# Mixture of experts on one core: experts on two token tiles side by side in 64-row tiles, third matrix summed over experts in PSUM

**Profiler page.** One profiled execution on the slowest core, in us unless ns is written; L12 is line 12 of the kernel. 1 busy time (PEld: TensorE's weight loads), 2 busy tenths in 40 slices (PEclk: granted clock), 3 DMA queues, 4 the chain that ended last, 5 costly groups with the idle time before them and its releaser, 6 DMA issues.

```text
span 1379.5 us, 26667 instructions
## 1 busy us (share of the span) xinstructions
PE 1081.7 (78%) x9974; PEld 589.3 (43%) x9974; DVE 762.4 (55%) x1151; ACT 676.0 (49%) x891; POOL 171.9 (12%) x160
## 2 busy tenths in 40 slices
PE   7999875595975687877578686468699978989996
PEld 3545463252563253555244455224333323742464
DVE  2003776377767467768448667627745424532255
ACT  2222445576855567756357855447782130033221
POOL 1000012112012112012112102202320000000022
PEclk9777998798888799789789799879799997665798
DMA  2101769630359640249850148930000000000000
GB/s 67 32 2 50 203 192 273 160 123 1 101 161 306 164 145 0 71 137 297 197 177 1 39 104 265 254 94 1 31 1 0 2 2 1 0 0 0 1 16 19
DMA packets 87332, 127.33 MB, mean 92 GB/s; under 512 B 47816, under 2 KB 47816, under 8 KB 87048
## 3 DMA queue, kind: packets, MB, share of 16 engines
q1 hardware_dynamic: 64032, 58.28, 15.8%
q10 hardware_dynamic: 23040, 67.12, 15.8%
q0 software_dynamic: 128, 0.14, 0.0%
HBM read 82.25 MB, written 9.57 MB: 67 GB/s over the span
## 4 chain that ended last, share of the span: by engine, by line
PE 46%; issue 21%; DVE 11%; DMA 11%; ACT 4%; POOL 3%; SPq 2%; DVEq 1%; POOLq 0%; ACTq 0%
DMA big<-zdram 6%; PE bank L1132 5%; PE bank L1287 3%; PE bank L1388 3%; DMA zdram<-stage 3%; PE bank L1099 3%; PE bank L1394 3%; PE bank L1172 3%; PE bank L1035 3%; PE bank L1024 2%; DVE eb L550 2%; PE bank L1144 2%; PE bank L1109 2%; PE bank L1379 2%; PE bank L1053 2%
## 5 line engine op out<-in xcount | busy, mean ns | idle before, releaser
L1196 PE MATMUL bank<-cst,abuf 128*128 128x256 f32 x512 | 138.3, 415 | 28.5 <-DMA abuf<-stage 18.6
L592 DVE BATCH_NORM_STATS2 stats<-hbuf 128x6 f32<-128x512 f32 x128 | 85.4, 688 | 106.8 <-ACT hbuf L930 103.6
L1196 PEld LDWEIGHTS bank<-cst,abuf 128*128 128x128 f32 x512 | 97.6, 202 | 96.7 <-issue 47.0
L1144 PE MATMUL bank<-big,cst 128*128 128x512 f32 x96 | 64.5, 807 | 81.9 <-DMA big<-zdram 80.1
L1172 PE MATMUL bank<-big 128*16 128x64 f32 x4096 | 81.6, 231 | 41.7 <-issue 37.7
L538 DVE TENSOR_SCALAR rb<-xd,tv 128x512 f32<-128x512 f32 x128 | 105.8, 868 | 14.8 <-DVE xd L532 11.5
L399 POOL TENSOR_TENSOR basis<-eb 128x512 f32<-128x512 f32 x32 | 41.3, 1290 | 521.2 <-DVE eb L550 521.2
L856 ACT ACTIVATE eb<-xd,tv 128x512 f32<-128x512 f32 x128 | 85.2, 714 | 35.2 <-POOL basis L405 26.7
L1132 PE MATMUL bank<-cst,abuf 128*64 128x64 f32 x2048 | 83.1, 247 | 20.1 <-DMA abuf<-stage 15.1
L588 DVE COPY stage<-bank 128x512 f32<-128x512 f32 x64 | 44.2, 691 | 94.5 <-DMA zdram<-stage 49.7
L1132 PEld LDWEIGHTS bank<-cst,abuf 128*64 128x64 f32 x2048 | 77.5, 160 | 43.6 <-issue 23.3
(11 more groups left out here) (260 smaller groups left out, 1774.1 us busy)
## 6 DMA issues: line engine op xcount, KB each, us to landing
big<-wspec ACTq DMA_DIRECT2D x96, 512.0 KB, 6.1
big<-wspec SPq DMA_DIRECT2D x32, 512.0 KB, 6.6
abuf<-stage SPq DMA_DIRECT2D x64, 256.0 KB, 3.5
abuf<-stage ACTq DMA_DIRECT2D x64, 256.0 KB, 4.1
zdram<-stage SPq DMA_DIRECT2D x256, 32.0 KB, 4.4
big<-zdram SPq DMA_DIRECT2D x48, 128.0 KB, 5.6
abuf<-toks SPq DMA_DIRECT2D x8, 256.0 KB, 3.8
posb<-pos SPq DMA_DIRECT2D x8, 256.0 KB, 8.3
```

Of the source, the lines that this page charges most:

```text
L592: V.bn_stats(stats[:, q, :], hbuf[:, q % BP, 512 * (q // BP):512 * (q // BP + 1)]).then_inc(o_stats, 1)
L1144: mm(banks[2 + ky % 2][:, :], c("idft_x", lo=P * (ky % 2), n=P), z2[ky // 2], start=True, stop=True).then_inc(i1_mm, 1)
L1196: ins = mm(banks[OB[(2 * pair + hh) % NO]][:, 256 * h:256 * (h + 1)], abuf[:, 2 * xg + h, P * (2 * jj + hh):P * (2 * jj + hh + 1)], c("idf ...
```

**Starting point.**

| what | before |
|---|---|
| median of 3 runs | 1374.88 us (1371.73 to 1382.94) |
| the profiled execution: time | 1381.15 us |
| the profiled execution: span | 1379.5 us |
| PE busy | 1081.7 us (78%) |
| weight loads (PEld) | 589.3 us (43%) |
| VectorE (DVE) busy | 762.4 us (55%) |
| ScalarE (ACT) busy | 676.0 us (49%) |
| GpSimd (POOL) busy | 171.9 us (12%) |
| mean granted TensorE clock | 0.842 |

**Task.**

```python
E, D, H, TOP_K = (6, 64, 64, 2)
ROUTER_H = D // 2
# features = layernorm(h), tokens of 64 channels
rh = relu(features @ router_w1 + router_b1)
expert_logits = softmax(rh @ router_w2 + router_b2, axis=-1)
top_w, top_i = top_k(expert_logits, TOP_K)
routing_weights = softmax(top_w, axis=-1)
h1 = relu(einsum('bsd,edh->bseh', features, expert_w1) + expert_b1)
h2 = relu(einsum('bseh,ehf->bsef', h1, expert_w2) + expert_b2)
expert_out = einsum('bsef,efo->bseo', h2, expert_w3) + expert_b3
sel = take_along_axis(expert_out, top_i[:, :, :, None], axis=2)
return h + sum(sel * routing_weights[..., None], axis=2)
```

**Modification.** Tokens are transposed two tiles at a time, so that the channels of the even tiles lie on partitions 0 to 63 and those of the odd ones on 64 to 127, in five chunks of up to 512 columns (1024 tokens). The first matrix is two matmuls of 64 rows (one for each half), the second four of 64 x 64; afterwards an expert has the even tiles on partitions 0 to 63 and the odd ones on 64 to 127. ScalarE evicts the second matrix of the first eight of 15 units, VectorE that of the others. The gates are transposed, and a matmul with a selector matrix (`sel`, 12 rows by 128 columns) spreads each expert's gates over 128 partitions in a PSUM bank; VectorE multiplies the hidden values by that bank. The third matrix then accumulates over the experts in PSUM, starting with the gates times the bias, and VectorE adds the residual. `gates`, `prod`, GpSimd's additions and the reduction go. GpSimd clears `gpad` once.

```diff
@@ -89,6 +89,10 @@
 ODD_POWERS = [(3, 1), (5, 3), (9, 4), (13, 3)]
 POWER_ROUNDS = 8 + len(ODD_POWERS)
 SCAN_AT = 35
+CHUNKS = [(c, 512 * c, 512 if c < 4 else 256) for c in range(5)]
+UNITS_OF = [(c, k) for c in range(5) for k in range(EP)]
+ACT_UNITS = 8
+GATES_AT = 11
 GA = 4
...
+        gpad = eb[:, :, :].rearrange("p a n -> p (a n)")[:, 0:64 * TILES // 2].rearrange("p (k g e) -> p k g e", g=2, e=32)
         wr1 = sp1[:, 8704:11204]
         lg = wr1[:, 0:216].rearrange("p (t e) -> p t e", e=E)
         pr = wr1[:, 216:432].rearrange("p (t e) -> p t e", e=E)
         gv = wr1[:, 432:432 + 216 * 6].rearrange("p (k t e) -> p k t e", k=6, e=E)
         gs = wr1[:, 1728:1728 + 12 * TILES].rearrange("p (k t) -> p k t", t=TILES)
-        gates = wr1[:, 2200:2200 + TILES * (E + 1)].rearrange("p (t e) -> p t e", e=E + 1)
         rh = [stage[:, 512 * i:512 * (i + 1)] for i in range(3)]
-        NM = EP * TILES // 4
-        ha = hb1[:, 0:512 * NM]
-        hr = [hb1[:, 512 * (NM + i):512 * (NM + i + 1)] for i in range(4)]
-        prod = [x[:, :, :].rearrange("p a n -> p (a n)")[:, 0:4 * (E + 1) * D].rearrange("p (t e d) -> p t e d", t=4, d=D)
-                for x in (eb, rb)]
+        hr = [hb1[:, 13824 + 512 * i:13824 + 512 * (i + 1)] for i in range(4)]
+
+        def hidden(c, e):
+
+            at = 512 * (E * c + e) if c < 4 else 512 * E * 4 + 256 * e
+            return hb1[:, at:at + CHUNKS[c][2]]
...
@@ -423,9 +431,9 @@
                 pool.wait_ge(pch, k + 1)
                 G(w, w, t, ALU.add).then_inc(skip, 1)
 
-            for n in range(9):
-                pool.wait_ge(gated, 4 * (n + 1))
-                G(prod[n % 2][:, :, 1:4, :], prod[n % 2][:, :, 1:4, :], prod[n % 2][:, :, 4:7, :], ALU.add).then_inc(halved, 1)
+            pool.wait_ge(tp_mm, B)
+            pool.wait_ge(skip, 1)
+            nc.gpsimd.memset(gpad, 0.0).then_inc(gates_zero, 1)
 
...
@@ vector engine
-                                        gates[:, i, :].unsqueeze(2).to_broadcast([P, E + 1, D]), ALU.mult).then_inc(gated, 1)
-                if n:
-                    w = w1[:, 4 * n - 4:4 * n, :]
-                    dve.wait_ge(halved, n)
-                    V.tensor_reduce(w, prod[(n - 1) % 2][:, :, 0:4, :].rearrange("p t e d -> p t d e"), axis=AX_X, op=ALU.add
-                                    ).then_inc(reduced, 1)
-                    dve.wait_ge(reduced, n)
-                    V.tensor_tensor(w1t[:, 4 * n - 4:4 * n, :], w, h2[:, 4 * n - 4:4 * n, :], ALU.add).then_inc(res, 1)
+            dve.wait_ge(gates_zero, 1)
+            for g in range(2):
+                ins = V.tensor_tensor(gpad[:, :, g, 0:2 * E], gv[:, 0].rearrange("p (k h) e -> p k (h e)", h=2),
+                                      gv[:, 3].rearrange("p (k h) e -> p k (h e)", h=2), ALU.add)
+            ins.then_inc(gate, 1)
+
+            for u in range(ACT_UNITS, len(UNITS_OF)):
+                ch, k = UNITS_OF[u]
+                for e in range(2):
+                    dve.wait_ge(e2_mm, 2 * u + e + 1)
+                    V.tensor_scalar(hidden(ch, 2 * k + e), banks[2 + e][:, 0:CHUNKS[ch][2]], c("eb2", lo=2 * k + e, n=1), 0.0,
+                                    ALU.add, ALU.max).then_inc(e2_dve, 1)
+            dve.wait_ge(e2_dve, 2 * (len(UNITS_OF) - ACT_UNITS))
+            dve.wait_ge(e2_act, 2 * ACT_UNITS)
+
+            for ch, _, n in CHUNKS:
+                for e in range(E):
+                    dve.wait_ge(gb_mm, E * ch + e + 1)
+                    x = hidden(ch, e)
+                    V.tensor_tensor(x, x, banks[GB[e]][:, 0:n], ALU.mult).then_inc(gated, 1)
+                t = slice(8 * ch, 8 * ch + n // 64)
+                for h in range(2):
+                    dve.wait_ge(e3_mm, 2 * ch + h + 1)
+                    V.tensor_tensor(w1t[:, t, :].rearrange("p (k h) d -> p h k d", h=2)[:, h],
+                                    banks[4 + h][:, 0:n // 2].rearrange("p (k d) -> p k d", d=D),
+                                    h2[:, t, :].rearrange("p (k h) d -> p h k d", h=2)[:, h], ALU.add).then_inc(res, 1)
 
...
@@ scalar engine
+            for ch, at, n in CHUNKS:
+                act.wait_ge(tp2_mm, ch + 1)
+                A(u2t[:, at:at + n], banks[5 + ch % 3][:, 0:n], ACT.Copy).then_inc(tp2_out, 1)
+            for h in range(2):
+                act.wait_ge(rh_mm, 1)
+                A(rh[h], banks[h][:, :], ACT.Relu, bias=c("rb1")).then_inc(rh_act, 1)
+            for h in range(2):
+                act.wait_ge(rh_mm, 2)
+                A(rh[2][0:32, 256 * h:256 * h + 256], banks[2 + h][0:32, 0:256], ACT.Relu, bias=c("rb1", slice(0, 32))
+                  ).then_inc(rh_act, 1)
+            for u in range(len(UNITS_OF)):
+                ch, k = UNITS_OF[u]
+                n = CHUNKS[ch][2]
+                for h in range(2):
+                    act.wait_ge(e1_mm, 2 * u + h + 1)
+                    if u >= 2:
+                        act.wait_ge(e2_mm, 2 * u - 2)
+                    A(hr[2 * (u % 2) + h][:, 0:n], banks[h][:, 0:n], ACT.Relu, bias=c("eb1", lo=k, n=1)).then_inc(e1_act, 1)
+                if u == 0:
                     act.wait_ge(gate, 1)
                     A(pr, lg, ACT.Exp).then_inc(gate_act, 1)
-                if m == 9:
+                if u == 5:
                     act.wait_ge(gate, 2)
                     A(gs[:, 7], gs[:, 6], ACT.Exp).then_inc(gate_act, 1)
+                if u == GATES_AT + 1:
+                    for cg, at, ng in CHUNKS:
+                        act.wait_ge(gt_mm, cg + 1)
+                        A(gtt[:, at:at + ng], banks[6 + cg % 2][0:64, 0:ng], ACT.Copy).then_inc(gt_out, 1)
+                if u < ACT_UNITS:
+                    for e in range(2):
+                        act.wait_ge(e2_mm, 2 * u + e + 1)
+                        A(hidden(ch, 2 * k + e), banks[2 + e][:, 0:n], ACT.Relu, bias=c("eb2", lo=2 * k + e, n=1)
+                          ).then_inc(e2_act, 1)
 
 
...
@@ tensor engine
+            for ch, at, n in CHUNKS:
+                if ch in (0, 2):
+                    pe.wait_ge(ln_dve, 6 if ch == 0 else 8)
+                if ch >= 3:
+                    pe.wait_ge(tp2_out, ch - 2)
+                for k in range(n // P):
+                    t = 8 * ch + 2 * k
+                    ins = tr(banks[5 + ch % 3][:, P * k:P * (k + 1)], un[:, t:t + 2, :].rearrange("p t d -> p (t d)"), c("ident"))
...
+            def halves():
+                for h in range(2):
+                    yield h, slice(64 * h, 64 * h + 64)
+
+            for ch, at, n in CHUNKS:
+                for h, rows in halves():
+                    ins = mm(banks[h if ch < 4 else 2 + h][32 * (ch % 4):32 * (ch % 4) + 32, 0:n], c("rw1", rows),
+                             u2t[rows, at:at + n], start=True, stop=True)
+                if ch >= 3:
+                    ins.then_inc(rh_mm, 1)
+            for h in range(2):
...
+
+            def first(u):
+                ch, k = UNITS_OF[u]
+                _, at, n = CHUNKS[ch]
+                if u:
+                    pe.wait_ge(e1_act, 2 * u)
+                for h, rows in halves():
+                    mm(banks[h][:, 0:n], c("ew1", rows, lo=P * k, n=P), u2t[rows, at:at + n], start=True, stop=True
+                       ).then_inc(e1_mm, 1)
+
+            def second(u):
+                ch, k = UNITS_OF[u]
+                n = CHUNKS[ch][2]
+                pe.wait_ge(e1_act, 2 * u + 2)
+                if u > ACT_UNITS:
+                    pe.wait_ge(e2_dve, 2 * (u - ACT_UNITS))
+                elif u:
+                    pe.wait_ge(e2_act, 2 * u)
+                for e, rows in halves():
+                    for h, out in halves():
+                        ins = mm(banks[2 + e][out, 0:n], c("ew2", rows, lo=64 * k, n=64), hr[2 * (u % 2) + h][rows, 0:n],
+                                 start=True, stop=True)
+                    ins.then_inc(e2_mm, 1)
 
             def gates_to_rows():
                 pe.wait_ge(gate, 3)
-                for g in range(9):
-                    if g >= 2:
-                        pe.wait_ge(gt_out, g - 1)
-                    for k in range(4):
-                        ins = tr(banks[7 - g % 2][0:E, P * k:P * (k + 1)], gates[:, 4 * g + k, 1:E + 1], c("ident"))
+                for ch, at, n in CHUNKS:
+                    if ch >= 2:
+                        pe.wait_ge(gt_out, ch - 1)
+                    for k in range(n // P):
+                        ins = tr(banks[6 + ch % 2][0:64, P * k:P * (k + 1)],
+                                 gpad[:, 4 * ch + k].rearrange("p g e -> p (g e)"), c("ident"))
...
-            def outputs(n):
-
-                for t in range(4):
-                    if n:
-                        pe.wait_ge(gated, 4 * (n - 1) + t + 1)
-                    for k in range(EP):
-                        m = EP * n + k
-                        mm(banks[4 + t][:, D + P * k:D + P * (k + 1)], ha[:, 512 * m + P * t:512 * m + P * (t + 1)],
```

(180 more changed lines are left out.)

**Forecast.** It took PE to bound the last 149 us. Full clock: -29 - 3.6 - 3 - 5 + 19 = -22 us; half clock in the first two matrices about +2; a mix of -9 gave 1366 us, range 1345 to 1400.

**Outcome.** Run time went up by 2.0%.

| what | before | after |
|---|---|---|
| median | 1375.67 us (4 runs) | 1404.41 us (4 runs, 1400.52 to 1409.2) |
| ratio, 95% interval | | 1.0204 (1.0151 to 1.0258) |
| the profiled execution: time, span | 1381.15, 1379.5 us | 1409.2, 1407.5 us |
| PE, PEld busy | 1081.7, 589.3 us | 1086.3, 618.8 us |
| DVE, ACT, POOL busy | 762.4, 676.0, 171.9 us | 741.6, 666.1, 156.3 us |

A forecast was written before the change was run, and what follows sets the result against it.

The forecast's parts named there:

- The first two matrices: First and second matrix of the experts: PE's work halves, ScalarE's evictions in series; 56 us full clock, 80 half, against 85.
- Gates and the end: Gates and transposes from 7.6 to about 4 us, 3 us saved before the experts, end from 12 to about 7.
- The third matrix: Last phase: 112 small records a chunk, 0.07 us overlapping or 0.125 not; 64 to 91 us in all against 45.
- The clock: PE's granted clock from the first two matrices on: full gives -22 us, half in those matrices alone about +2.
- a mix: Clock between full throughout (-22 us) and half in the first two matrices alone (about +2): taken as -9 us, 1366 us.
- the other side: Half clock through both phases, third matrix taking twice its time: about 1415 us; slower by over 1% given 0.30.
- the bad case: Half clock through both phases because PE waits for ScalarE and VectorE between bursts: kernel about 1415 us.

**Why the prediction was wrong.**

It forecast 1366 us, between 1345 and 1400, and the kernel took 1404.4. The main cause is TensorE's granted clock in the last phase, which holds the gates' spreads and the third matrix: 1.00 under the old third matrix, 0.50 in nearly all of the new phase, which took 97.6 us where 64 were forecast and the old third matrix had taken about 45. Two edits in a row gave 27 of the 29 us back. With the third matrix on 128 rows with 128 moving columns, instead of 64 with 64, the kernel took 1394.7 us, a gain of 9.7 us on the medians with ranges that overlap. With the spreads padded from 12 to 128 rows besides, and no column or wait changed, it took 1377.1 us, at a clock of 1.00 in nearly all of the phase. That second step, 17.6 us, shows that the clock is the cause, and that the rows of the spreads decide it there.

- **The first two matrices.** It said that 64-row pairs and 64 x 64 tiles halve TensorE's work, that single banks make ScalarE the new limit, and that 85 us become 56 to 80. This was right: with the gates' transposes they took 72 us against 92, in units of 5.4 to 6.5 us where ScalarE evicts everything, with 22 us of waiting for it.
- **Gates and the end.** Right: 3 us for the gates against 7.6, and 7.2 us behind the last matmul against 12. The 3 us forecast before the experts did not show (they begin at 1230.8 against 1230.4), since the layer norm ahead of them ended 2.6 us later (1222.6 against 1220.0).
- **The third matrix, a term that was mis-sized.** It gave 0.07 us a record if matmuls on different row tiles overlap, and 64 us for the phase. For the third matrix's own records that is right at full clock: the one pair of token tiles that ran at full clock, in a kernel without spreads, took 0.062 us a record. At half clock it is 0.115, and the two biases of a pair, 12 rows each on the same rows, took 1.04 us where 0.28 had been counted. 18 x 3.79 = 68 us, and the spreads, which also ran at half, were busy 25 more.
- **The clock, the step that failed.** It took "a mix", half clock in part of the first two matrices and full clock behind them, and kept half clock in both phases for the other side, at 1415 us. The first half of that was right. The second failed: the old third matrix has clock 1.00, but it is 128-row matmuls with 128 moving columns, and the new phase has 12-row and 64-row ones, and ran at 0.50. The reason that it named for the bad case, TensorE's pauses between bursts, was not the one that held the clock down: without multiplication and pauses the kernel took 1395.0 us (one execution) with TensorE busy 10.00 of 10.00 us at clock 0.50.
- **What else could have lost the clock and did not.** The kernel before with its third matrix moved behind all units, so that small and large matmuls no longer alternate, kept 1.00 and took 1382.7 us. With dense 128-row matmuls, most of 512 columns, added to the 128-row third matrix, the clock came back after each chunk's spreads, and they cost nothing that the runs can tell (1395.9 against 1394.7 us).

The Trainium skill, "TensorE: Matmul & The Clock Gate", in Part 1, has the array idle at 1.2 GHz and a busy one at 2.4 GHz. By that rule the last phase, in which TensorE is busy about nine tenths of the time, would have kept the full clock. The trace disagrees: busy 10.00 of 10.00 us at 0.50. The same page, in Part 3, says that a weight load overlaps with running matmuls only when its row group differs. The trace agrees: at half clock a record with 64 moving columns took 0.115 us with alternating 64-row tiles, and one with 64 moving columns and the same load of 128 columns about 0.21 us (48 records in 10.00 us, at clock 0.50) in the 128-row matmuls ahead of the layer norm.

What stays open: by what measure the chip grants the clock. The rows of the spreads decided it where nothing else of TensorE's work was changed; but the rows are not all of it. The 128-row matmuls ahead of the layer norm, with 64 moving columns behind each load of 128, also lose the full clock, in the kernel before too. So the 64-row third matrix, which has the same 64 columns to a load, may be held at half by its few rows, by its few columns, or by both; no run parts them. What brings the clock down at the start of the last phase is open as well: it falls there even with 128-row spreads. Nor is the way back explained. In the kernel with the third matrix alone on 128 rows the clock returned once, in the first chunk, and in no later one; the old 512-column units ran 62 us at 0.50, and at 1.00 where they came to it at full clock.

**What to carry to other kernels.**

Row tiles halve TensorE's time where the moving side is long (512 columns: at half clock 4 us of a unit served 1024 tokens instead of 512). Where each weight load of 128 columns serves only 64, they bring little: a block-diagonal matrix on all rows did the same work in half as many loads and the same time (12 records in 2.86 us against 24 in 2.75 at half clock, 1.53 against 1.49 at full). Before a dense stage is rewritten into matmuls of few rows or few moving columns, read what its granted clock is now, and price the new stage at half of that too. Matmuls of few rows and many columns can be padded with zero rows: the spreads took no longer for it, and the kernel took 18 us less. Even so the change won nothing: with the clock mostly back the kernel took the time of before (ratio 1.0027), as what the change won in the first two matrices (20 us) and behind the last matmul (5 us) went into a last phase of 70.7 us against 45.

**What the runs showed of the hardware.**

- In a kernel whose third matrix has 128 rows, spreads of 12 rows by 512 columns lost the full clock within about 3 us in the second chunk (they begin at 1316.3, the clock falls at about 1319.4). With the same spreads padded to 128 rows it stayed at 1.00 from 1310 to 1360.
- Matmuls on all 128 rows with 64 moving columns behind loads of 128 columns lost the full clock within 3 us too, and ran at 0.50 for over 20 us with TensorE busy 10.00 of 10.00 us.
- Once at 0.50 it stayed there while TensorE had work: 95 us in the changed kernel, busy about nine tenths of the time, and 62 us in the units before the change, busy all of it.
- With 128-row matmuls, waits of 1.5 us did not cost the full clock; behind a wait of 2.8 us it was 0.50 for about 3 us.
- Two 12-row matmuls one after the other on the same rows took 0.26 us a record at half clock, more than twice the 0.115 us of 64-row matmuls that alternate between the halves of the array.
- 18 extra matmuls of 128 rows (16 of 512 columns, 2 of 256) added no time that the runs can tell, 1395.9 against 1394.7 us, because the clock was higher for the others.
